# Graph-network kernel, node stage: the second loop product as one float32 matmul per block instead of three products of split operands

## The edit

The ReLU of `psH` is evicted once, by ScalarE, as a float32 tile `h1`; VectorE's eviction of `loB` in the node stage is dropped. The second loop weights are loaded unsplit into a tile of their own, `loop2`, and their split in the first edge stage is dropped. In the node stage TensorE makes the second product with 4 float32 matmuls of 128x256 an iteration, `h1` by `loop2`, where it made 12 of F32R parts. `hiB` and `loB` stay, half as wide, for the messages of the edge stages. The first product is as it was.

```diff
@@ -91,8 +91,8 @@
         basis_raw = sb("basis_raw", [P, KH, B * D])
         basis_hi = sb("basis_hi", [P, KH, B * D], F32R)
         basis_lo = sb("basis_lo", [P, KH, B * D], F32R)
-        loop_hi = sb("loop_hi", [P, 2, KH, D], F32R)
-        loop_lo = sb("loop_lo", [P, 2, KH, D], F32R)
+        loop_hi = sb("loop_hi", [P, 1, KH, D], F32R)
+        loop_lo = sb("loop_lo", [P, 1, KH, D], F32R)
 
         src_i = sb("src_i", [P, ET], I32)
         type_i = sb("type_i", [P, ET], I32)
@@ -116,8 +116,10 @@
         xg = sb("xg", [P, XC, TG * D])
         hiA = sb("hiA", [P, 2, W2], F32R)
         loA = sb("loA", [P, 2, W2], F32R)
-        hiB = sb("hiB", [P, 2, W2], F32R)
-        loB = sb("loB", [P, 2, W2], F32R)
+        hiB = sb("hiB", [P, 2, D], F32R)
+        h1 = sb("h1", [P, 2, W2])
+        loop2 = sb("loop2", [P, KH, D])
+        loB = sb("loB", [P, 2, D], F32R)
         same = sb("same", [P, 2, P], F32R)
         junk = sb("junk", [P, P])
         dup = sb("dup", [P, 2])
@@ -216,7 +218,6 @@
         c_lo = sem("c_lo")
         c_m1 = sem("c_m1")
         c_hi2 = sem("c_hi2")
-        c_lo2 = sem("c_lo2")
         c_m2 = sem("c_m2")
         c_t2 = sem("c_t2")
         c_v = sem("c_v")
@@ -280,8 +281,8 @@
                     sp.dma_start(t[lo:hi, :], v[lo * ET:hi * ET].rearrange("(p t) -> p t", t=ET)).then_inc(done, 16)
                 sp.dma_start(t[FULL:P, 0:REST], flat(v[FULL * ET:E])).then_inc(done, 16)
 
-            def load_weights(l, loop_w):
-                sp.dma_start(loop_raw, loop_w.rearrange("(k p) n -> p k n", p=P)).then_inc(s_w[l], 16)
+            def load_weights(l, t, loop_w):
+                sp.dma_start(t, loop_w.rearrange("(k p) n -> p k n", p=P)).then_inc(s_w[l], 16)
 
             def load_bias(l, bias):
                 for j in range(TG):
@@ -316,7 +317,7 @@
             load_list(type_i, edge_type, s_type)
             for l, comp in ((0, comp1), (1, comp2)):
                 sp.dma_start(comp_d[:, l * B:(l + 1) * B], comp).then_inc(s_comp, 16)
-            load_weights(0, loop_w1)
+            load_weights(0, loop_raw, loop_w1)
             load_list(dst_i, dst, s_dst)
             load_bias(0, bias1)
             for part in range(ROW_PARTS):
@@ -337,8 +338,7 @@
                         init_agg(0, done1)
                         done1 += 1
                 if t == 2:
-                    sp.wait_ge(s_loop_lo, 1)
-                    load_weights(1, loop_w2)
+                    load_weights(1, loop2[:, :, :], loop_w2)
                 if t == MR + 2:
                     sp.wait_ge(s_agg[0], 16 * NG)
                     load_bias(1, bias2)
@@ -654,7 +654,6 @@
                         pe.wait_ge(c_hi, q + 2)
                         pe.wait_ge(c_lo, q + 2)
                         after(pe, c_hi2, q)
-                        after(pe, c_lo2, q)
                         s = (k + 1) % 2
                         for nh in range(KH):
                             o = psH[s][:, nh * 2 * P:(nh + 1) * 2 * P]
@@ -675,20 +674,16 @@
                         last.then_inc(c_m1, 1)
                     if ran(q, NQ):
                         if isinstance(q, int) and q == 0:
-                            pe.wait_ge(s_loop_hi, 2)
-                            pe.wait_ge(s_loop_lo, 2)
+                            pe.wait_ge(s_w[1], 16)
                         pe.wait_ge(c_hi2, q + 1)
-                        pe.wait_ge(c_lo2, q + 1)
                         after(pe, c_t2, q - 1)
                         s = k % 2
                         for j in range(2):
                             o = psK[s][:, j * D:(j + 1) * D]
                             for nh in range(KH):
                                 c = (nh * 2 + j) * P
-                                for h, w in ((hiB, loop_hi), (hiB, loop_lo), (loB, loop_hi)):
-                                    last = pe.matmul(o, h[:, s, c:c + P], w[:, 1, nh, :],
-                                                     start=(j == 0 and nh == 0 and h is hiB and w is loop_hi),
-                                                     stop=(j == 1 and nh == KH - 1 and h is loB), skip_group_check=True)
+                                last = pe.matmul(o, h1[:, s, c:c + P], loop2[:, nh, :], start=(j == 0 and nh == 0),
+                                                 stop=(j == 1 and nh == KH - 1), skip_group_check=True)
                         last.then_inc(c_m2, 1)
 
             node_loop(pe, nodes_c)
@@ -809,8 +804,6 @@
                         magg_e(t - 1)
                     if l == 0 and t + 2 < ET:
                         norm_e(t + 2)
-                    if l == 0 and t == 4:
-                        split_loop(1)
 
             act.wait_ge(e[1]["mm"], NBK * ET)
             act.wait_ge(e[1]["smm"], ET)
@@ -847,7 +840,7 @@
                     if ran(q + 1, NQ):
                         act.wait_ge(c_m1, q + 2)
                         after(act, c_m2, q)
-                        act.activation(hiB[:, (k + 1) % 2], psH[(k + 1) % 2][:], ACT.Relu).then_inc(c_hi2, 1)
+                        act.activation(h1[:, (k + 1) % 2], psH[(k + 1) % 2][:], ACT.Relu).then_inc(c_hi2, 1)
                     if ran(q - 3, NQ):
                         s = (k - 3) % 2
                         act.wait_ge(c_nmr, q - 2)
@@ -1091,8 +1084,6 @@
                             dve.tensor_tensor(msg[:, s], acc[:, s, 0], acc[:, s, 1], ALU.add).then_inc(el["msg"], 1)
 
                 looped(dve, 0, ET // TE + 1, 2, edges)
-                if l == 0:
-                    split_loop(1)
 
             aggregate_nodes(1)
             finish_nodes(1)
@@ -1139,10 +1130,6 @@
                         for r in range(2):
                             last = dve.bn_stats(cst[:, r], v[:, j % 4, r * D:(r + 1) * D])
                         last.then_inc(c_st, 1)
-                    if ran(q + 1, NQ):
-                        s = (k + 1) % 2
-                        dve.wait_ge(c_hi2, q + 2)
-                        split_lo(loB[:, s], psH[s], hiB[:, s], W2, c_lo2)
                     if ran(q - 1, NQ):
                         dve.wait_ge(c_st, q)
                         after(dve, c_nmr, q - 2)
```

## The computation

```python
def _rgcn_layer(h, basis, comp, loop_w, bias, src, dst, etypes, enorm):
    hsrc = h[src]
    coef = comp[etypes]
    msg = jnp.zeros_like(hsrc)
    for b in range(basis.shape[0]):
        msg = msg + coef[:, b:b + 1] * (hsrc @ basis[b])
    msg = msg * enorm
    agg = jax.ops.segment_sum(msg, dst, num_segments=h.shape[0])
    return agg + bias + h @ loop_w
...
h0 = jnp.maximum(_layernorm(x, axis=-1), 0.0)
h = jax.nn.relu(_rgcn_layer(h0, basis1, comp1, loop_w1, bias1, src, dst, etypes, enorm))
h = jax.nn.relu(_rgcn_layer(h, basis2, comp2, loop_w2, bias2, src, dst, etypes, enorm))
h = h + h0
mu = h.mean(-1, keepdims=True)
var = ((h - mu) ** 2).mean(-1, keepdims=True)
out = x + (h - mu) * jax.lax.rsqrt(var + LN_EPS) * ln_g + ln_b
```

## Where the time went without the edit

| what | value |
|---|---|
| time, median of 3 runs (lowest to highest) | 2517.03 us (2516.32 to 2517.33) |
| profiled execution: its own time, its span | 2515.62 us, 2513.5 us |
| PE busy, span | 93% |
| DVE busy, span | 81% |
| ACT busy, span | 45% |
| POOL busy, span | 50% |
| granted TensorE clock, mean | 0.989 of full speed |

### Its profile

One profiled execution on the slowest core, in us unless ns is written; L12 is line 12 of the kernel. 1 busy time (PEld: TensorE's weight loads), 2 busy tenths in 40 slices (PEclk: granted clock), 3 DMA queues, 4 the chain that ended last, 5 costly groups with the idle time before them and its releaser, 6 DMA issues.

```text
span 2513.5 us, 50839 instructions
## 1 busy us (share of the span) xinstructions
PE 2347.6 (93%) x13720; PEld 2027.7 (81%) x13720; DVE 2045.1 (81%) x5816; ACT 1142.3 (45%) x2664; POOL 1265.3 (50%) x999
## 2 busy tenths in 40 slices
PE   5999989999999799999999999899988888988896
PEld 4888778888888688888888888798888888888885
DVE  4877768777777777777777777699999999999998
ACT  3333333333333222222222222377777777777775
POOL 3224554444444233333333333367777777777777
PEclk9999999999999899999999999999999999999998
DMA  9996776676433233333333343467666666666673
GB/s 348 403 403 165 218 190 210 216 245 214 99 84 74 69 84 88 90 88 84 83 84 85 84 136 83 121 205 240 234 234 234 234 234 234 234 240 233 234 248 115
DMA packets 178173, 452.67 MB, mean 180 GB/s; under 512 B 23850, under 2 KB 82762, under 8 KB 178054
## 3 DMA queue, kind: packets, MB, share of 16 engines
q1 hardware_dynamic: 134470, 396.21, 45.4%
q0 software_dynamic: 40864, 52.68, 11.8%
q10 hardware_dynamic: 2720, 2.62, 0.3%
HBM read 259.02 MB, written 192.42 MB: 180 GB/s over the span
## 4 chain that ended last, share of the span: by engine, by line
PE 58%; DVE 20%; issue 16%; POOL 3%; DMA 1%; DVEq 1%; ACT 0%; SPq 0%; POOLq 0%; ACTq 0%
PE psM L620 51%; DVE dst_row L1119 6%; DVE cst L1140 5%; DVE dst_row L1111 4%; PE psT L569 2%; PE psT L594 2%; DVE cmv L1151 2%; POOL agg L487 2%; PE psS L583 1%; PE psS L581 1%; DVE cnr L1134 1%; DVE loB L878 1%; DVE cnr L1125 1%; POOL cr L473 1%; DVE loA L878 1%
## 5 line engine op out<-in xcount | busy, mean ns | idle before, releaser
L981 DVE SCALAR_TENSOR_TENSOR xg<-psM,cw,xg 128x256 f32<-128x256 f32 x1568 | 684.3, 478 | 355.9 <-PE psM L620 353.1
L620 PE MATMUL psM<-basis_hi,hiA 128*128 128x512 f32 x1960 | 796.3, 406 | 22.9 <-DVE loA L878 22.9
L620 PE MATMUL psM<-basis_hi,loA 128*128 128x512 f32 x1960 | 778.8, 397 | 0.0
L620 PE MATMUL psM<-basis_lo,hiA 128*128 128x512 f32 x1960 | 775.9, 396 | 0.0
L487 POOL DMA_INDIRECT agg<-magg,sidx x156 | 248.4, 1592 | 717.4 <-ACT magg L767 478.2
L620 PEld LDWEIGHTS psM<-basis_hi,hiA 128*128 128x128 f32 x1960 | 370.7, 189 | 93.8 <-issue 27.5
L620 PEld LDWEIGHTS psM<-basis_hi,loA 128*128 128x128 f32 x1960 | 370.8, 189 | 89.2
L620 PEld LDWEIGHTS psM<-basis_lo,hiA 128*128 128x128 f32 x1960 | 372.6, 190 | 67.7
L542 POOL TENSOR_TENSOR dst_row<-dst_row,g_bc 128x512 f32<-128x512 f32 x196 | 251.0, 1281 | 222.8 <-ACT dst_row L856 220.0
L736 ACT ACTIVATE xg<-psM,cw 128x256 f32<-128x256 f32 x392 | 164.7, 471 | 370.4 <-DVE xg L1091 225.3
L689 PE MATMUL psM<-loop_hi,hiB 128*128 128x256 f32 x784 | 236.1, 301 | 73.4 <-issue 73.3
(11 more groups left out here) (99 smaller groups left out, 4313.5 us busy)
## 6 DMA issues: line engine op xcount, KB each, us to landing
xg<-in_x_dram SPq DMA_DIRECT2D x196, 512.0 KB, 5.1
agg<-agg_init SPq DMA_DIRECT2D x194, 512.0 KB
basis_raw<-agg SPq DMA_DIRECT2D x98, 512.0 KB, 6.5
dst_row<-agg SPq DMA_DIRECT2D x98, 512.0 KB, 3.5
out_dram<-xg SPq DMA_DIRECT2D x97, 512.0 KB, 4.2
pre_e<-xg SPq DMA_DIRECT2D x98, 128.0 KB, 4.0
xg<-pre_e SPq DMA_DIRECT2D x98, 128.0 KB, 2.9
dst_row<-in_dst_dram SPq DMA_DIRECT2D x10, 625.0 KB, 12.0
```

The source lines that it names most:

```text
L620: last = pe.matmul(psM[b][:], h[:, k % 2, kh * P:(kh + 1) * P], w[:, kh, b * W2:(b + 1) * W2], start=(n == 0), stop=(n == 3 * KH - 1))
L981: dve.scalar_tensor_tensor(out=acc[:, s, j], in0=psM[b][:, j * D:(j + 1) * D], scalar=cw[:, s, n + 2:n + 3], in1=acc[:, s, j], op0=ALU.mul ...
```

## Timing with the edit

| | before | after |
|---|---|---|
| time, median (lowest to highest) | 2517.18 us (2516.32 to 2518.76) | 2462.15 us (2458.06 to 2466.05) |
| profiled execution: time, span | 2515.62 us, 2513.5 us | 2461.84 us, 2459.7 us |

A forecast was written before the change was run, and what follows sets the result against it. VectorE was taken to bound the node stage before, TensorE after: 2.31 us kept plus 1.9 us float32 product gives 4.21 us for 4.30, 18 us less over 196 iterations. Forecast 2499 us, range 2465 to 2570.

The forecast's parts named there:

- VectorE sets the pace before the change: Node stage, kernel before: VectorE sets the pace, busy 241.46 of 250 us against TensorE's 223.81.
- An iteration takes 4.30 us, so the stage some 842 us: Node stage, kernel before: four iterations in the chain of waits take 17.19 us, one 4.30, all 196 some 842 us.
- TensorE takes over the pace at 4.21 us: Node stage after: TensorE needs 2.31 + 1.9 = 4.21 us without a gap, 0.09 us less an iteration, 18 us in all.
- VectorE alone would allow 3.63 us: Node stage: without the 0.667 us eviction of `loB`, VectorE's iteration could fall from 4.30 to 3.63 us, 131 us in all.
- most of the eviction's time did go missing: Node stage: most of what VectorE gains is not had, because TensorE takes over; 18 us saved instead of 131 us.
- The estimate of a full-precision product: TensorE's second product: a float32 matmul is four single passes, 1.93 us at most an iteration, nearer 1.9 us.
- the prediction's way to the slower side: Second product: float32 matmuls also show weight loading, 0.55 us each; 4.51 us an iteration, 2558 us; chance of slower 0.38.

The follow-up runs named there:

- the shifted kernel: Kernel before, products and eviction of `loB` untouched, with 60 semaphore increments that nothing waits for ahead of VectorE's node loop: 2494.50 us, ratio 0.9903.
- the padded one: Kernel after, with 17 more semaphore increments that nothing waits for in VectorE's part of the node loop's body: 2486.30 us, ratio 0.9873.

## Looking back

### Why the prediction was wrong

The main cause of the 55 us is work taken off VectorE. With VectorE's eviction of `loB` alone left out, and the second product still 12 F32R matmuls, the kernel took 2461 us, the same as with the whole change (2462 us); with the eviction put back beside the float32 product it took 2517 us, as before (2518 us). The float32 product neither gained nor cost anything in these kernels. The gain has two parts. Some 24 us are stalls at the end of the node loop's body that are gone; they depend on where VectorE's code lies and not on the work: 60 idle instructions ahead of the unchanged loop took the kernel before from 2518 to 2494 us, and 17 idle instructions inside the new loop took the kernel after from 2462 to 2486 us. Whether the change escapes them by the shorter loop or by the loop's place is not told apart. The other 31 us are a shorter iteration: 4.29 us without the stalls (836.6 us for 195 steps in the shifted kernel), 4.13 us after the change.

- **VectorE sets the pace before the change: right.** A product that is 0.22 us longer on TensorE cost nothing as long as VectorE kept its eviction (ratio 1.000).
- **An iteration takes 4.30 us, so the stage some 842 us: this step failed first.** The figure came from 17 us of the chain of waits that held no end of the loop's body. From the first to the last of the 196 additions of `agg2` it is 4.42 us. VectorE stood still before that addition nine times for some 2.5 us, once at each jump back to the start of the loop's body. The profile names TensorE's product as the releaser. That cannot be it: the 80th addition starts at 1984.16 us, and the 80th product, the one it reads, ended at 1979.37 us:

```profile
1981.44 0.23 DVE L1151 BATCH_NORM_AGGREGATE cmv<-cst 128x2 f32<-128x6 f32 x2
1984.16 0.69 DVE L1111 TENSOR_TENSOR dst_row<-psM,dst_row 128x512 f32<-128x512 f32 x1 [2.48 <-PE psM L689]
```

```profile
1979.09 0.28 PE L689 MATMUL psM<-loop_hi,loB 128*128 128x256 f32 x1
```

  The sum of the prediction had no term for these 24 us. The Trainium skill (Runtime: NRT & Kernel Launch, Instruction fetch mechanics) says that a taken branch whose target is no longer held makes the engine wait until its code has been fetched. The runs agree: 96 packets of the instruction queue with the stalls, in the kernel before, in the padded one and in the one with the eviction put back, and 51 or 52 without them; the 45 more are five to a stall.
- **TensorE takes over the pace at 4.21 us: wrong.** The float32 matmul was mis-sized: 0.43 us, not 0.475 us, so that TensorE needs 4.03 us and not 4.21 us. But TensorE did not take over: with the product short again, VectorE still free of the eviction, the time stayed at 2461 us. TensorE, its records covering 249 of 250 us, was not what the iteration of 4.13 us waited for. VectorE went on setting the pace. That the forecast of 4.21 us lies near the measured 4.13 us is luck.
- **VectorE alone would allow 3.63 us: wrong, and this hides the second error.** It subtracted the whole 0.667 us of the eviction, and an iteration became only some 0.16 us shorter. Half of the eviction's time comes back at once: it lay between `bn_stats` and the `bn_aggr` that waits for it, and their starts came only 0.34 us closer (1.25 to 0.91 us). Some 0.1 us more comes back at the larger operation that adds `h0`, which grew from 853 to 944 ns with the change, on the same shapes; the rest is spread over smaller growths. The groups of 1800 to 2300 us, before and after:

```profile
L1119 DVE SCALAR_TENSOR_TENSOR dst_row<-dst_row 128x512 f32<-128x512 f32 x112 | 95.6, 853 | 0.0
...
L1134 DVE SCALAR_TENSOR_TENSOR cnr<-cmv,cnr 128x2 f32<-128x2 f32 x112 | 67.7, 604 | 1.9
```

```profile
L1110 DVE SCALAR_TENSOR_TENSOR dst_row<-dst_row 128x512 f32<-128x512 f32 x121 | 114.2, 944 | 0.0
...
L1125 DVE SCALAR_TENSOR_TENSOR cnr<-cmv,cnr 128x2 f32<-128x2 f32 x121 | 73.7, 609 | 2.1
```

  The subtraction also took the rest of VectorE's pace for its own work, and part of it is time for which GpSimd holds VectorE, before and after alike. The small multiply of 128x2 in these rows lasts 0.15 us in one iteration and 1.06 us in the next; in that next, after the change, it starts at 2106.18 us and ends at 2107.24 us, with GpSimd's addition, which began at 2105.48 us and lasted 1.75 us:

```profile
2105.48 1.75 POOL L537 TENSOR_TENSOR xg<-xg,b_bc 128x512 f32<-128x512 f32 x1
...
2106.18 1.06 DVE L1125 SCALAR_TENSOR_TENSOR cnr<-cmv,cnr 128x2 f32<-128x2 f32 x1
```

  With GpSimd's addition cut from 512 to 32 columns, and no eviction, the kernel fell from 2461 to 2383 us, the small multiply from 601 to 157 ns on average, and an iteration came down to 3.73 us, about TensorE's own need. The operation that adds `h0` did not become shorter there (992 ns), so that GpSimd also holds it is read from its timeline and not tested by itself. With the small multiply moved to fill the wait of `bn_aggr`, that wait went from 21.4 to 1.5 us in 500 us, yet the kernel rose to 2494 us, as the addition of `h0` rose from 954 to 1319 ns and the small multiply from 601 to 739 ns. So most of the eviction's time did go missing, as the prediction said, but to VectorE's own wait and to longer operations of VectorE, not to TensorE. The Trainium skill (Advanced Engine Details and Errata, VectorE Performance Modes, Mode Summary) says that the second Vector port to SBUF is shared with GpSimd, and that GpSimd's instructions and VectorE's two-port ones block each other. The 1.06 us against 0.15 us fit that; no run here shows whether the multiply uses that port.
- **The estimate of a full-precision product: right in kind.** A float32 matmul of 256 columns takes 0.43 us against 0.121 us for an F32R one, 3.6 times. The Trainium skill (FP8 and Floating Point Precision, TensorE Precision Notes) says four passes; the trace shows two records for each matmul, 0.216 us apart, and no run splits them further. The 0.55 us of the prediction's way to the slower side, in which the loading of the weights shows, stands in no row; the 0.43 us is less than four F32R passes of 0.121 us would take.

Put together, the step that failed is the pace: before the change it lacked the stalls (4.30 us for 4.42 us, some 24 of the 37 us between forecast and result), and after it TensorE was given the pace at 4.21 us where VectorE kept it at 4.13 us.

### What to carry to other kernels

Take the pace of a loop from the first to the last of one operation, not from a quiet stretch, and look once at the end of the loop's body. An engine that idles there although what it reads was made long ago may be waiting for its own code: count the instruction packets, and shift the code with idle instructions to see whether it goes. Do not subtract an operation's duration from an engine's pace before checking which of its neighbours' waits it had filled and which other engine holds it.

### What the hardware showed that was not expected

- The place of a loop's code alone was worth 24 us of 2518 us, with the same instructions in the loop and 60 more ahead of it. Nothing in the table of waits says so: the same stall of some 2.5 to 3 us was put down to TensorE in one kernel, and to ScalarE or TensorE in another.
- A product of 4 float32 matmuls cost TensorE 1.73 us, only 0.22 us more than the 12 F32R matmuls that it replaces (1.51 us between the same marks, from 2107.56 to 2109.07 us in the kernel before).
- TensorE's records covered 249.23 of 250 us in a stretch where 0.22 us an iteration less of its work changed nothing: a full share of busy time was no sign of the limit.
